# Gate and up of the feed-forward part by units of two chunks, over both gate banks, with all steps in a new order

**Profiler page.** The page is one execution under the profiler, slowest core; times in us unless marked ns, Lnnn a source line. Parts: engine busy times, 40 slices in busy tenths (PEclk is TensorE's granted clock), DMA queues, the critical chain, the costliest instruction groups (busy, mean ns, idle before and its releaser), DMA issues. The chain is left out here.

```text
span 359.5 us, 10067 instructions
## 1 busy us (share of the span) xinstructions
PE 342.7 (95%) x3288; PEld 229.6 (64%) x3288; DVE 296.9 (83%) x801; ACT 262.5 (73%) x501; POOL 197.3 (55%) x509
## 2 busy tenths in 40 slices
PE   8888999989999999999999999999999999999894
PEld 8756556444566556567575767575757476676683
DVE  5588877898889999999879798979898985656886
ACT  4663558778887999677798988898767879686340
POOL 7533030611756376274857565756745669659555
PEclk9999999999999999999999999999999999999999
DMA  5258758036673656566665554584858244222101
GB/s 156 58 138 184 179 138 147 31 105 142 182 181 107 141 148 176 164 126 168 137 178 123 149 152 98 158 174 113 193 133 185 61 127 122 66 78 77 60 17 58
DMA packets 63969, 46.10 MB, mean 128 GB/s; under 512 B 13014, under 2 KB 61014, under 8 KB 63918
## 3 DMA queue, kind: packets, MB, share of 16 engines
q1 hardware_dynamic: 63918, 45.47, 51.3%
HBM read 26.91 MB, written 18.04 MB: 125 GB/s over the span
## 5 line engine op out<-in xcount | busy, mean ns | idle before, releaser
L1105 DVE TENSOR_REDUCE mx<-sc 128x4 f32<-128x1024 f32 x128 | 154.2, 1217 | 19.2 <-PE sc L678 17.5
L928 ACT ACTIVATE pr<-sc 128x1024 f32<-128x1024 f32 x128 | 130.2, 1024 | 23.1 <-PE sc L694 22.6
L710 PE MATMUL pvp<-pr,va 128*32 128x256 f32 x1024 | 65.2, 384 | 0.0
L678 PE MATMUL sc<-ks,qs 48*128 48x256 bf16 x512 | 49.1, 272 | 3.0 <-DVE mx L1105 2.5
L872 PE MATMUL bank_d<-x3T,wg_sb 128*128 128x256 f32 x154 | 50.0, 406 | 0.8 <-DVE hidden L1217 0.7
L694 PE MATMUL sc<-qs,ks 51*128 51x256 bf16 x512 | 48.4, 273 | 0.3
L1358 POOL TENSOR_TENSOR hidden<-hidden,rwb 128x256 f32<-128x256 f32 x60 | 42.8, 731 | 5.7 <-DMA rwb<-rw_dram 5.7
L873 PE MATMUL bank_d<-x3T,wu_sb 128*128 128x256 f32 x154 | 45.8, 379 | 0.0
L710 PEld LDWEIGHTS pvp<-pr,va 128*32 128x32 f32 x1024 | 28.3, 109 | 23.6 <-issue 9.0
L1272 POOL TENSOR_TENSOR rstd<-vareps,mhalf 128x2 f32<-128x2 f32 x60 | 41.9, 698 | 0.0
L1011 ACT ACTIVATE th<-bank_d 128x256 f32<-128x256 f32 x77 | 29.3, 383 | 15.4 <-PE bank_d L873 14.3
(11 more groups left out here) (145 smaller groups left out, 511.2 us busy)
## 6 DMA issues: line engine op xcount, KB each, us to landing
rwb<-rw_dram SPq DMA_DIRECT2D x30, 256.0 KB, 4.5
qk_dram<-parts SPq DMA_DIRECT2D x30, 192.0 KB, 2.5
qs<-qk_dram SPq DMA_DIRECT2D x30, 192.0 KB, 4.5
ks<-qk_dram SPq DMA_DIRECT2D x30, 192.0 KB, 4.6
qk_dram<-parts SPq DMA_DIRECT2D x30, 128.0 KB, 2.3
pv_dram<-pv_sb SPq DMA_DIRECT2D x14, 256.0 KB, 2.2
...
```

Source lines behind the costliest of these rows:

```text
L678: mm = pe.matmul(sc[pair][:, u, c, :], q[rows, s, c * P:(c + 1) * P], k[rows, s, :], start=True, stop=True)
L710: mm = pe.matmul(pvp[32 * j:32 * j + 32, g, :], values[:, X * c + 4 * g + j, 32 * tt:32 * tt + 32], pr[:, k, c * N:(c + 1) * N], start=(tt ...
L928: nc.scalar.activation(pr[:, 2 * s:2 * s + 2, :].rearrange("p k n -> p (k n)"), sc[PAIR["s2", b, s]][:].rearrange("p u c n -> p (u c n)"), ...
L1105: nc.vector.tensor_reduce(mx[b % 2][:, :, :, s].rearrange("p c u -> p u c"), sc[PAIR["s1", b, s]][:], AX.X, ALU.max).then_inc(max_done, 1)
```

**Timings so far.**

- time, median of 3 runs: 360.78 us (360.42 to 360.8)
- the profiled execution's own time: 361.32 us
- its span: 359.5 us
- TensorE matmul, busy: 342.7 us, 95%
- VectorE, busy: 296.9 us, 83%
- ScalarE, busy: 262.5 us, 73%
- GpSimd, busy: 197.3 us, 55%
- granted TensorE clock: 0.999 of full speed

**Computes.**

```python
# x: (16, 256, 128) f32; 16 heads of 8; E = 8 experts of F = 64; a shared expert of 128; top 2
x = x + layernorm(attn(layernorm(x), w_qkv, w_out))
x = x + layernorm(ffn(layernorm(x), ...))

def ffn(x):
    logits = xf @ Wr + expert_bias
    top_v, top_i = top_k(logits, 2)
    rw = zeros_like(logits).at[tokens, top_i].set(softmax(top_v))
    gate = einsum('td,edf->tef', xf, Wg)
    up = einsum('td,edf->tef', xf, Wu)
    h = silu(gate) * up
    eo = einsum('tef,efd->ted', h, Wd)
    out = einsum('te,ted->td', rw, eo)
    return out + (silu(xf @ Sg) * (xf @ Su)) @ Sd
```

**Change tried.** The five chunks become three units: chunks 0 and 1, chunks 2 and 3, and chunk 4 (the shared expert), which now comes last instead of first. For a unit of two, TensorE waits until both gate banks are free, fills both with four matmuls, and signals once. ScalarE then takes one tanh over the gate halves of both banks (512 columns), and VectorE makes each of the two products over 512 columns. The single unit uses the second bank, and in the last two items the third bank. The number of matmuls is the same; per item there are 3 tanh instead of 5, and 6 products instead of 10. The tick lists are all new; below, those of the steps around the gate banks stand for the rest.

```diff
--- before.py
+++ after.py
@@ -29,162 +29,154 @@
 X2_RING = 8
 X_RING = 10
 
+UNITS = [(0, 1), (2, 3), (4,)]
 ORDER = [4, 0, 1, 2, 3]
-BANK = [1, 0, 1, 0, 1]
...
-    "x3T": [1060, 1660, 2168, 2604, 3024, 3572, 4024, 4464, 4916, 5384, 5820, 6252, 6684, 6956, 7244, 7432],
-    "router": [1080, 1720, 2228, 2644, 3056, 3632, 4080, 4488, 4948, 5448, 5852, 6288, 6700, 6984, 7264, 7476],
-    "gu0": [1148, 1748, 2276, 2680, 3124, 3660, 4144, 4520, 4980, 5488, 5900, 6396, 6720, 7000, 7280, 7464],
-    "gu1": [1212, 1860, 2296, 2824, 3268, 3708, 4156, 4648, 5104, 5580, 5984, 6412, 6744, 7028, 7308, 7488],
-    "gu2": [1376, 1916, 2404, 2852, 3280, 3760, 4252, 4660, 5136, 5588, 6000, 6504, 6800, 7128, 7324, 7504],
-    "gu3": [1484, 2008, 2448, 2916, 3344, 3908, 4276, 4712, 5200, 5644, 6112, 6532, 6832, 7144, 7364, 7528],
-    "gu4": [1544, 2060, 2524, 2936, 3488, 3920, 4344, 4832, 5292, 5732, 6156, 6632, 6908, 7204, 7440, 7552],
-    "tanh0": [1188, 1812, 2300, 2704, 3212, 3704, 4164, 4580, 5052, 5508, 5916, 6428, 6756, 7040, 7316, 7484],
-    "tanh1": [1236, 1892, 2320, 2832, 3284, 3764, 4216, 4664, 5132, 5592, 6012, 6444, 6776, 7048, 7336, 7512],
-    "tanh2": [1400, 1944, 2440, 2888, 3320, 3780, 4280, 4716, 5176, 5656, 6024, 6540, 6836, 7148, 7360, 7540],
-    "ha0": [1284, 1816, 2308, 2736, 3248, 3716, 4172, 4592, 5064, 5532, 5932, 6440, 6768, 7064, 7340, 7492],
-    "hb0": [1320, 1884, 2324, 2760, 3264, 3732, 4180, 4632, 5080, 5564, 5964, 6464, 6784, 7080, 7348, 7508],
-    "hb1": [1360, 1984, 2420, 2892, 3300, 3820, 4248, 4680, 5156, 5612, 6060, 6500, 6812, 7100, 7412, 7536],
-    "ha2": [1464, 1996, 2488, 2900, 3356, 3876, 4292, 4732, 5220, 5664, 6048, 6548, 6848, 7164, 7408, 7556],
-    "hb2": [1524, 2032, 2504, 2920, 3412, 3900, 4332, 4776, 5272, 5700, 6100, 6564, 6872, 7188, 7444, 7568],
-    "hb4": [1628, 2152, 2592, 3012, 3564, 4004, 4420, 4896, 5364, 5780, 6240, 6668, 6948, 7232, 7480, 7648],
-    "down": [1788, 2720, 3176, 3580, 4084, 4576, 5040, 5500, 5908, 6328, 6648, 6924, 7212, 7388, 7612, 7656],
...
+    "x3T": [1024, 1708, 2188, 2596, 3060, 3492, 3920, 4292, 4808, 5200, 5496, 5972, 6268, 6544, 6792, 6960],
+    "router": [1044, 1744, 2216, 2628, 3096, 3524, 3948, 4364, 4840, 5228, 5524, 6016, 6296, 6568, 6824, 6980],
+    "gu0": [1064, 1788, 2260, 2680, 3156, 3564, 3976, 4412, 4868, 5264, 5624, 6048, 6320, 6612, 6852, 6996],
+    "gu1": [1432, 1936, 2352, 2804, 3260, 3716, 4060, 4516, 4976, 5344, 5752, 6152, 6400, 6696, 6928, 7072],
+    "gu2": [1544, 2112, 2476, 2900, 3368, 3836, 4192, 4708, 5136, 5440, 5912, 6232, 6496, 6752, 6964, 7088],
+    "tanh0": [1088, 1832, 2300, 2752, 3200, 3608, 4012, 4464, 4904, 5292, 5660, 6092, 6356, 6660, 6888, 7036],
+    "tanh1": [1480, 1968, 2376, 2836, 3296, 3772, 4112, 4604, 5032, 5376, 5792, 6180, 6448, 6720, 6956, 7096],
+    "tanh2": [1596, 2128, 2492, 2956, 3408, 3856, 4212, 4740, 5156, 5448, 5932, 6252, 6512, 6764, 6984, 7112],
+    "ha0": [1216, 1872, 2320, 2764, 3204, 3644, 4032, 4480, 4920, 5308, 5692, 6108, 6372, 6664, 6908, 7052],
+    "hb0": [1328, 1892, 2328, 2772, 3232, 3692, 4036, 4484, 4940, 5316, 5732, 6124, 6384, 6676, 6916, 7060],
+    "hb1": [1520, 2084, 2444, 2872, 3328, 3804, 4148, 4640, 5088, 5420, 5872, 6208, 6484, 6740, 6976, 7128],
+    "ha2": [1620, 2144, 2532, 3016, 3436, 3868, 4228, 4780, 5180, 5464, 5948, 6260, 6528, 6780, 7028, 7124],
+    "hb2": [1648, 2172, 2568, 3032, 3452, 3880, 4268, 4796, 5192, 5472, 5956, 6264, 6532, 6784, 7032, 7140],
+    "down": [1680, 2564, 3028, 3416, 3884, 4300, 4764, 5172, 5564, 5976, 6240, 6508, 6760, 6884, 7108, 7156],
...
@@ -334,8 +326,8 @@
         rwT = ring(2, "rwT", [P, 32])
         rwb = ring(2, "rwb", [P, 4, 4, TT, 32])
 
-        th = ring(CHUNKS, "th", [P, N])
-        ha = ring(CHUNKS, "ha", [P, N])
+        th = sb("th", [P, CHUNKS, N])
+        ha = sb("ha", [P, CHUNKS, N])
         hidden = sb("hidden", [P, 2, CHUNKS + 4, N])
         hb = [hidden[:, r, 0:CHUNKS] for r in range(2)]
         hw = [hidden[:, r, CHUNKS:] for r in range(2)]
@@ -356,16 +348,25 @@
         sc = [psum(f"sc{r}", [P, 2, TT, N]) for r in range(2)]
         pvp = psum("pvp", [P, 2, N])
         bank_a = psum("bank_a", [P, 512])
-        bank_d = [psum(f"bank_d{n}", [P, 512]) for n in range(2)]
+        gate_up = psum("gate_up", [P, 2, 512])
+        bank_d = [gate_up[:, n, :] for n in range(2)]
 
         FREE = LAST - 1
-        banks = [bank_d[0], bank_d[1], bank_a]
-
-        def bank_of(b, n):
-            return (1, 0, 2)[(CHUNKS * (b - FREE) + n) % 3] if b >= FREE else BANK[n]
-
-        def chunk_bank(b, n):
-            return banks[bank_of(b, n)]
+
+        def unit_banks(b, unit):
+
+            if len(UNITS[unit]) == 2:
+                return gate_up[:]
+            return bank_a[:].rearrange("p (j n) -> p j n", j=1) if b >= FREE else gate_up[:, 1:2]
+
+        def gates(b, unit):
+            return unit_banks(b, unit)[:, :, 0:N]
+
+        def ups(b, unit):
+            return unit_banks(b, unit)[:, :, N:2 * N]
+
+        def unit_of(tile, unit):
+            return tile[:, UNITS[unit][0]:UNITS[unit][-1] + 1]
 
         down_at = {LAST - 2: pvp[:, 0, :], LAST - 1: sc[1][:, 0, 0, :]}
         last_down_at = [pvp[:, 0, 0:P], sc[1][:, 1, 0, 0:P]]
@@ -862,19 +863,30 @@
                     for c in range(TT):
                         mm = pe.matmul(dst[:, c * E:(c + 1) * E], x3T[b % 2][:, c * P:(c + 1) * P], wr_sb[:], start=True, stop=True)
                     mm.then_inc(router_done, 1)
-                for n in range(CHUNKS):
+                for n in range(len(UNITS)):
                     if (b := due(tick, f"gu{n}")) is not None:
                         fill(f"gu{n}", b)
                         pe.wait_ge(x3T_copied, b + 1)
-                        bank = bank_of(b, n)
-                        dst = banks[bank]
-                        turn(a_empty if bank == 2 else d_empty[bank])
-                        pe.matmul(dst[:, 0:N], wg_sb[:, ORDER[n], :], x3T[b % 2][:], start=True, stop=True)
-                        pe.matmul(dst[:, N:2 * N], wu_sb[:, ORDER[n], :], x3T[b % 2][:], start=True, stop=True).then_inc(gu_done, 1)
-                        if bank == 2:
-                            a_empty = (h_done, CHUNKS * b + n + 1)
+                        pair = len(UNITS[n]) == 2
+                        if pair:
+                            turn(d_empty[0])
+                            turn(d_empty[1])
+                        elif b >= FREE:
+                            turn(a_empty)
                         else:
-                            d_empty[bank] = (h_done, CHUNKS * b + n + 1)
+                            turn(d_empty[1])
+                        for j, chunk in enumerate(UNITS[n]):
+                            dst = unit_banks(b, n)
+                            pe.matmul(dst[:, j, 0:N], wg_sb[:, chunk, :], x3T[b % 2][:], start=True, stop=True)
+                            mm = pe.matmul(dst[:, j, N:2 * N], wu_sb[:, chunk, :], x3T[b % 2][:], start=True, stop=True)
+                        mm.then_inc(gu_done, 1)
+                        used = (h_done, len(UNITS) * b + n + 1)
+                        if pair:
+                            d_empty[0] = d_empty[1] = used
+                        elif b >= FREE:
+                            a_empty = used
+                        else:
+                            d_empty[1] = used
                 if (b := due(tick, "down")) is not None:
                     fill("down", b)
                     if b == 0:
@@ -884,7 +896,7 @@
                         d_empty[0] = (down_copied, b + 1)
                     if b == LAST:
                         pe.wait_ge(down_copied, LAST - 1)
-                    pe.wait_ge(h_done, CHUNKS * (b + 1))
+                    pe.wait_ge(h_done, len(UNITS) * (b + 1))
                     if b < LAST - 1:
                         pe.wait_ge(hw_done, 4 * (b + 1))
                     for c in range(TT):
@@ -996,19 +1008,19 @@
                 if (b := due(tick, "x3T_copy")) is not None:
                     act.wait_ge(x3T_done, b + 1)
                     if b >= 2:
-                        act.wait_ge(gu_done, CHUNKS * (b - 1))
+                        act.wait_ge(gu_done, len(UNITS) * (b - 1))
                     nc.scalar.copy(x3T[b % 2][:], last_x3T_at if b == LAST else bank_d[1][:, 0:N]).then_inc(x3T_copied, 1)
                 if (b := due(tick, "ge")) is not None:
                     act.wait_ge(gd_done, b + 1)
                     if b >= 2:
                         act.wait_ge(gp1_done, b - 1)
                     nc.scalar.activation(ge[b % 2][:], gd[b % 2][:], ACT.Exp).then_inc(ge_done, 1)
-                for n in range(CHUNKS):
+                for n in range(len(UNITS)):
                     if (b := due(tick, f"tanh{n}")) is not None:
-                        act.wait_ge(gu_done, CHUNKS * b + n + 1)
+                        act.wait_ge(gu_done, len(UNITS) * b + n + 1)
                         if b:
```

(128 more changed lines are left out.)

**Predicted.** The prediction took VectorE and TensorE together as the bound. VectorE's 9.2 us, with ScalarE's 5.8 us alongside, was the most to come off; TensorE absorbing half left about 4.5 us, giving 356.3 us, range 350.5 to 363.5 us.

**Outcome.** Change in run time: +2.4%.

The changed kernel takes 370.24 us (median of 4 runs, 369.24 to 370.35) against 360.79 us, a ratio of 1.0235 with an interval of 1.0203 to 1.0268: slower by 9.5 us, where 4.5 us less had been forecast. The profiled execution has a span of 368.4 us. A ratio is estimated over all runs of both kernels and isn't the quotient of the two medians: 2.35% of 360.79 us is 8.5 us where the medians differ by 9.5. A difference between kernels is therefore known to about 1 us, and where it matters both readings are given.

What follows compares the result with a forecast made beforehand.

Steps and rivals of the forecast that it cites:

- The first step: VectorE across the kernel: taking fixed costs off it shortens the time, with half of 9.2 us kept, about 4.5 us.
- The second step: At VectorE's gate products: one of 512 columns for two of 256 saves 144 ns a pair.
- The term of 9.2 us: VectorE's saving from merged products: four pairs an item at 144 ns, 0.58 us, over 16 items.
- The third step: At the gate banks: TensorE waits 0.25 us longer before each of 32 pairs, 8 us, about 364.3 us; slower chance 0.27.

**Why the prediction was wrong.**

The change merges the gate and up work of two chunks of the hidden width into one unit over two PSUM banks, and puts all steps in a new order. It was forecast to bring 4.5 us; it cost 9.5 us (370.24 against 360.79 us; ratio 1.0235, interval 1.0203 to 1.0268, which is 8.5 us).

**The main cause.** TensorE stands more: the span less its busy time went from 16.8 to 25.1 us, with the same matmuls and at a granted clock of 0.99 to 1.00 of full speed in both kernels, while VectorE and ScalarE were busy for 5.0 and 4.1 us less. The new arrangement of the steps and the common hand-over of both banks cost TensorE this time, and the wide operations gave only a little back. Three parts were measured:

- The new order without the merging, with every chunk taking and freeing its own bank and with operations of 256 columns, was 1.78% slower than the kernel before, 6.4 us by the ratio and 6.0 us by the medians (367.76 against 361.73 us). It includes the shared expert's chunk coming last, in the bank of the chunk just before it, and the last two items using their third bank less.
- Taking both banks, signalling once and freeing both together, in that order, raised this to 3.14% (373.22 us): 5.5 us more on the same chip by the medians, 4.9 us by the ratios. TensorE's idle time before the gate matmuls rose from 1.8 to 6.8 us, and it was mostly the last product of the unit before that they waited for.
- Making one operation of 512 columns out of two of 256 gave 2.0 us (medians) to 2.9 us (ratios) back, down to the 2.35% of the change.

Where TensorE stands, in us of each stretch of the profiled execution (the stretches don't hold quite the same work, since the kernels drift apart):

| | 0 to 80 us | 80 to 320 us | 320 us to the end | in all |
|---|---|---|---|---|
| before | 7.7 | 2.2 | 6.9 | 16.8 |
| new order, every chunk on its own | 8.3 | 5.6 | 9.4 | 23.2 |
| new order, both banks held together | 8.4 | 7.7 | 11.6 | 27.8 |
| the changed kernel | 8.5 | 6.9 | 9.8 | 25.1 |

Of the 8.3 us more, 4.7 us lie in the 240 us of the middle and 2.8 us in the last stretch, where the batch runs out and there is little else for TensorE to do.

**The first step: a saving on VectorE shortens the kernel.** The prediction saw VectorE busy for 34.5 to 35.3 of 40 us and TensorE's row full, took both as the bound, and let half of VectorE's saving through. This step failed. When products and tanh in the kernel before were made shorter by leaving out columns, which took 7.7 us off VectorE's busy time and 4.5 us off ScalarE's, the time stayed at 361.04 against 361.14 us (ratio 0.9985, interval 0.9967 to 1.0002). What VectorE, busy for about 88% of a stretch, was spared didn't reach the end of the kernel. TensorE, whose row read 40.00 of 40 us, is what is left as the bound, and 67% of the chain that ended last in that run is its work; no run shortened TensorE's stream to prove it. The question could have been asked beforehand: with TensorE's stream no shorter, the forecast gain had to come out of TensorE's idle time, and from 80 to 320 us that was 2.2 us in all, so far as its records show it.

**The second step: the size of the saving.** The sum took 2 x 410 - 676 = 144 ns for a pair of products. The 512-column product took 681 ns, as estimated, but two of 256 in a row took 0.75 us together, not 0.82, because the second starts 0.34 us after the first. The saving of a pair is therefore about 0.06 us, 64 x 0.06 = 3.8 us, and VectorE's busy time shows 3.9 us between the two kernels that differ in the width of the operations alone: 295.8 against 291.9 us. The term of 9.2 us was too large by more than twice. In the same way two tanh took 0.66 us and a wide one 0.60. In the changed order, where a unit's tanh and products lie between TensorE and the banks that it waits for, this was worth 2 to 3 us.

**The third step: the risk of holding both banks.** The prediction named it, as 0.25 us for each of 32 pairs, 8 us, which with half of the saving kept gave 364.3 us. The mechanism is real and 5.5 us is near that size, though it isn't a toll on each pair: of the 5.6 us in which gate matmuls waited for a unit's last product, 3.9 us fell behind 320 us. One merged unit in mid-kernel held its banks for 4.04 us, where the same two chunks on their own were through in 3.52 us: the first tanh then runs while TensorE fills the second bank, whereas for the merged unit ScalarE stood for 0.90 us and VectorE for 0.70 us before they began. Even so TensorE was busy for 4.05 of the 4.18 us up to the next unit, with matmuls of other items. The risk was given too small a chance, since it was set against a gain that the kernel before didn't show when it was handed the saving outright.

The Trainium skill, Perfetto Trace Analysis, section Optimizing Scalar/DVE Operations, says that grouping into larger operations can improve throughput if the engine is saturated, and that where ScalarE and VectorE aren't, but make other engines stand, breaking operations up may let the work complete sooner. This case agrees with the second half: the kernel with every chunk's operations and hand-over on their own was faster than the changed one (1.0178 against 1.0235 of the kernel before), and 5.5 us faster than the one with operations of the same size behind a single signal. The first half was met only in part: VectorE wasn't saturated (83% of the span), a saving on it gave nothing in the kernel before, and yet wide operations gave 2 to 3 us where the banks were held together. The same page of the Trainium skill, Perfetto Trace Analysis, section Matmuls, wants independent matmul groups to rotate through different banks so that the evacuation of one overlaps the next group's matmuls; a unit over both banks gives this up. On the order of the kernel before, merged units were about 13 us slower than single chunks at the same places (406.05 against 392.89 us), their wide operations included.

**The step that was missing: the order.** The prediction gave the new tick lists no price at all, and their share of 6.0 to 6.4 us is the largest. More than half of it, 3.5 us, lies at a hand-over that the change doesn't touch: TensorE's idle time before the matmuls of the second scores went from 0.3 to 3.8 us, where they wait for ScalarE's exponentials and VectorE's row maxima; before the gate matmuls it grew by 1.0 us. A range was set from 350.5 to 363.5 us as if the order were neutral. How much hangs on it was shown in the order of the kernel before, by moving the first chunk of each unit to the place of its second (and the matmuls of seven of 32 units further back): with nothing merged, the time went to 392.89 us (ratio 1.0877), and VectorE stood for 30.5 us, 10.6 us before, ahead of the first products of chunks, most of it for tanh. In the new order, moving the second chunk's matmuls one step of TensorE later, with its tanh and products behind them, cost 16.5 us. With the same merged operations, the new order takes 370.24 us, and the old one, with the units put into it by a simple rule, 406.05 us. So of the two orders the new one bears units over two banks far better, and it costs 1.78% by itself.

**What stays open.** Which moves in the new order cost its 6.0 to 6.4 us wasn't isolated: it differs everywhere, and the waits that grew are stops of under a microsecond each. The changed sequence of the banks wasn't tried apart from the order either; before 320 us no wait of a gate matmul for a product shows in the new order with chunks on their own, and behind it these waits make 1.5 us against 0.2 us before. Whether the two chunks standing back to back is what makes it worse was tried only by an edit that disturbed other places, and is not decided. That no order for merged units reaches 360.8 us wasn't shown; two orders were tried.
